# Decoder layer on one core: on TensorE, cross scores of a unit placed ahead of the self values

**Trace summary.** The page is one execution under the profiler, slowest core; times in us unless marked ns, Lnnn a source line. Parts: engine busy times, 40 slices in busy tenths (PEclk is TensorE's granted clock), DMA queues, the critical chain, the costliest instruction groups (busy, mean ns, idle before and its releaser), DMA issues. The chain is left out here.

```text
span 2105.7 us, 57084 instructions
## 1 busy us (share of the span) xinstructions
PE 1502.0 (71%) x19716; PEld 1199.8 (57%) x19716; DVE 1799.7 (85%) x3020; ACT 1252.7 (59%) x2132; POOL 1072.4 (51%) x923
## 2 busy tenths in 40 slices
PE   0289998988988988988898997599995000000599
PEld 0278887877877877877787876244442000000488
DVE  6579998988988988988988997388886899999686
ACT  0157776776776776766777776244443656665232
POOL 4037777776777777766776787200000444444000
PEclk9799999999999999999999998699998555555799
DMA  2134443334334333433333332266665666665796
GB/s 87 43 93 125 120 120 106 118 103 120 117 93 119 117 108 99 119 118 103 115 112 116 116 93 72 71 238 236 239 228 188 215 237 224 237 228 207 260 331 236
DMA packets 285834, 317.38 MB, mean 151 GB/s; under 512 B 52656, under 2 KB 185024, under 8 KB 285632
## 3 DMA queue, kind: packets, MB, share of 16 engines
q1 hardware_dynamic: 264384, 280.77, 41.4%
q10 hardware_dynamic: 21248, 33.56, 4.3%
HBM read 169.62 MB, written 138.15 MB: 146 GB/s over the span
## 5 line engine op out<-in xcount | busy, mean ns | idle before, releaser
L1010 POOL TENSOR_TENSOR self_p_lo<-self_p,self_p_hi 128x512 f16<-128x512 f32 x256 | 296.8, 1159 | 140.3 <-ACT self_p L736 132.1
L1592 PE MATMUL bank<-w_down_t,o_hi 128*128 128x256 f16 x384 | 106.0, 276 | 365.0 <-DVE o_lo L1552 365.0
L996 POOL TENSOR_TENSOR cross_u<-cross_y,cross_mx 128x480 f32<-128x480 f32 x256 | 252.6, 987 | 171.0 <-DVE cross_mx L863 169.3
L1010 POOL TENSOR_TENSOR cross_p_lo<-cross_p,cross_p_hi 120x512 f16<-120x512 f32 x256 | 296.9, 1160 | 6.4 <-ACT cross_p L736 6.3
L1592 PEld LDWEIGHTS bank<-w_down_t,o_hi 128*128 128x128 f16 x384 | 38.0, 99 | 370.2 <-DVE o_lo L1552 365.5
L1397 POOL TENSOR_TENSOR o_prod<-o_g_n,o_sig 128x1536 f32<-128x1536 f32 x32 | 153.9, 4810 | 182.4 <-DVE o_sig L1419 182.4
L844 DVE TENSOR_REDUCE self_mx<-bank 128x4 f32<-128x512 f32 x256 | 174.7, 682 | 37.7 <-PE bank L570 36.7
L734 ACT ACTIVATE self_p_hi<-bank 128x512 f16<-128x512 f32 x256 | 152.6, 596 | 86.6 <-PE bank L604 86.5
L1187 ACT ACTIVATE stage<-bank 128x512 f32<-128x512 f32 x192 | 114.6, 597 | 149.5 <-PE bank L1169 141.8
L734 ACT ACTIVATE cross_p_hi<-bank,shift 120x512 f16<-120x512 f32 x256 | 178.8, 698 | 16.4 <-PE bank L604 16.4
L849 DVE SCALAR_TENSOR_TENSOR self_u<-bank,self_mx 128x512 f32<-128x512 f32 x256 | 176.9, 691 | 11.0
(11 more groups left out here) (202 smaller groups left out, 5508.2 us busy)
## 6 DMA issues: line engine op xcount, KB each, us to landing
raw_scratch<-stage SPq DMA_DIRECT2D x64, 768.0 KB, 3.5
q_stack<-q_scratch SPq DMA_DIRECT2D x192, 128.0 KB, 2.5
o_g_in<-raw_scratch SPq DMA_DIRECT2D x32, 768.0 KB, 4.6
u_in<-raw_scratch SPq DMA_DIRECT2D x32, 768.0 KB, 6.1
o_scratch<-o_sb ACTq DMA_DIRECT2D x32, 768.0 KB, 3.6
o_in<-o_scratch SPq DMA_DIRECT2D x16, 1536.0 KB, 9.7
q_scratch<-q_t SPq DMA_DIRECT2D x64, 256.0 KB, 2.4
x_scratch<-x SPq DMA_DIRECT2D x64, 256.0 KB, 2.2
```

What stands on the lines that cost most here:

```text
L996: pool.tensor_tensor(C.u[:, r, :].rearrange("p (h n) -> p h n", h=HU), C.y[:, r, :].rearrange("p (h n) -> p h n", h=HU), C.mx[:, r, :].uns ...
L1010: pool.tensor_tensor(att_.p_lo[0:n, kk % 4, :], att_.p32[0:n, kk % 2, :], att_.p_hi[0:n, kk % 4, :], ALU.subtract).then_inc(att_.s_lo, 1)
```

**Old kernel.**

| | us |
|---|---|
| median of 3 runs | 2106.1 (2102.34 to 2106.15) |
| the profiled execution's own time | 2107.49 |
| its span | 2105.7 |
| TensorE products busy | 1502.0 (71%) |
| VectorE busy | 1799.7 (85%) |
| ScalarE busy | 1252.7 (59%) |
| GpSimd busy | 1072.4 (51%) |

**Computes.**

```python
# x (32, 256, 256), ctx (32, 120, 256), 16 heads of 16
def attn(q, k, v, mask):                     # per batch and head
    scores = einsum('bhqd,bhkd->bhqk', q, k) * scale
    a = softmax(where(mask, scores, NEG), axis=-1)
    return einsum('bhqk,bhkd->bhqd', a, v)
x = x + attn_self(layernorm(x)) @ Wo + bo    # causal, window of 64
x = x + attn_cross(layernorm(x), ctx) @ Wo + bo
x = x + ffn(layernorm(x))                    # quantised SiLU block, 768 wide
```

**Modification.** In TensorE's list, each slot's cross scores are issued directly behind the self scores; then come the self values and the cross values. The semaphores, their counts and all other engines' lists stay as they are.

```diff
@@ -707,8 +707,8 @@
                     for k in range(UNITS):
                         if it.has(SELF):
                             scores_self(it, k)
+                        scores_cross(it, k)
                         weighted_values(A, it, k)
-                        scores_cross(it, k)
                         weighted_values(C, it, k)
                         for name in JOBS[k]:
                             job(it, name)
```

**After the run.** Change in run time: +0.45%.

The changed kernel takes 2111.5 us (median of 20 runs, 2105.1 to 2120.8) where the kernel before takes 2103.8 us (20 runs, 2096.2 to 2108.8): a ratio of 1.0045, 95% interval 1.0032 to 1.0058. It is slower by 7.7 us by the medians. The two profiled executions are nearer to each other, 2105.7 and 2108.3 us of span, so single sums from the two traces have to be read with care.

The account below looks back on a forecast made before the run. VectorE (712.61 of 800 us busy) was taken as tighter than TensorE (720.72), which is late only at the loop's head. Of at most 14 us removable, 0.6 us survives: 2105 us forecast, 8 in 10 between 2098 and 2111.

Parts of the forecast that it names:

- The mechanism at the loop's head: At the loop's head, earlier cross scores remove at most 14 us of VectorE's wait; about 0.6 us survives.
- nothing else costs: In all other units the 0.38 us of cross products change places with slack work, adding no time.
- The slower side: Self values up to 0.38 us later hold up VectorE once per batch: 12 us added, 2118 us; slower chance 0.15.

**Why the prediction was wrong.**

At each turn of the rolled loop, which holds two batches, TensorE stands still twice, for 1.4 to 2.4 us each time in the two kernels, without waiting for anything that the profile shows: ahead of the first products, and again 30 weight loads later ("the second pause").

**The mechanism at the loop's head was right.** It was said that VectorE's wait for cross scores, 14.7 us in the attention phase, would go and nearly all of it come back, since VectorE next needs ScalarE's high part of the normalised input, and ScalarE waits for TensorE, which hesitates either way. The wait is gone, and the one for ScalarE grew from 0.4 to 10.3 us. The unit in which the second pause lies took 6.59 us on VectorE before and 6.49 us after, mean of 12 turns: as forecast, hardly anything of the wait was won.

**The step that failed was that nothing else costs**: "the change adds no instruction and removes none", and the cross products "change places with work that has slack", since "in all other units VectorE doesn't wait for either kind of scores worth speaking of". The instructions are the same, but not what lies between them. Self scores and self values load weights 64 columns wide, cross scores and cross values 128 wide. The old order kept the 64-wide work together. The new order changes width twice more in each unit, behind products of 256 and of 240 columns, and the weight loads stand idle there: 30.3 us ahead of the cross scores and 34.3 us ahead of the self values in 800 us of the changed kernel, mostly 0.20 us at a time. TensorE's work on a unit's scores and values became 0.24 us longer (1.49 to 1.73 us). The Trainium skill says in "TensorEngine Tiling (Array Packing)", Key Properties, that changing the tiling mode, and not only the tile, drains TensorE. The trace agrees for the two new changes, with 0.20 us at each; at the old change, behind products of 17 columns, it shows no idle time. And VectorE had a second place without slack, which the prediction, looking only for waits for scores, left out: in the second unit of each turn it already waited for the high part of the keys, 11.7 us in the attention phase, and that wait grew to 19.9 us.

**The main cause of the measured slowdown is these two changes of width in each unit.** It is shown best where the second pause is out of the way. With 50 small products ahead of the pipeline, which remove it, the old order took 2071.4 us and the new one 2082.5 us. The new order with its cross scores in two halves of 64 columns, also without the pause, took 2073.7 us. So of 11.1 us, 8.9 us went with the changes of width, and 2.2 us, which is within the runs' uncertainty, are left to the order itself. Two more pairs without the pause have the same sign: an unchanged order with one extra full-width product per unit took 35.8 us more than with two half-width products of as many columns (2098.1 and 2062.4 us), and the changed order took 26.4 us more than the old one where both had those half-width products (2088.8 and 2062.4 us). In the kernels as they are, with the pause, a wait shows it: in 800 us VectorE waited for the keys 6.8 us before, 12.8 us after, and 6.9 us in the changed order with cross scores in halves and the pause in the same place.

**Why so little of it reaches the end.** 192 units in the loop times 0.24 us would be 46 us; but TensorE is mostly ahead. In the two kernels without the second pause the mean time from one self maximum to the next, by its place in the loop, says where it counts: it grew in the first three units of a turn, from 4.40, 3.56 and 3.92 us to 4.67, 3.81 and 4.15 us, behind the pause that remains; all other units together shrank by 0.11 us. That is 0.65 us a turn and 7.8 us in 12 turns (878.5 and 886.3 us for the loop). With the halves the three units are back at 4.45, 3.51 and 3.91 us. TensorE's own waits for VectorE shrank meanwhile from 38.4 to 20.4 us in 800 us: its slack took the rest. Why the gaps of 35.8 and 26.4 us in the other pairs are so much larger, at the same 0.23 us a unit, was not followed up; these kernels have more work on TensorE and so less slack (with the full-width extra product in the old order, the waits for VectorE are 14.1 us).

**What stays open.** In the kernels as they are the difference is 7.7 us by medians. In 800 us TensorE's products stood 19.6 and 17.8 us in the two pauses before the change and 18.7 and 13.0 us after it; that this accounts for 7.7 in place of 11.1 us was only argued. And when the changes of width were taken out of the changed kernel with the pause put back in its place, the time stayed at 2111.3 us. The second unit of a turn came back there (4.04 us against 4.71), but in the profiled execution the pauses were 10.9 us longer (42.6 against 31.7 us); why, and whether they are so in the other executions, isn't known. So a part of the order itself isn't excluded in the presence of the pause. Nor is it without: the old order with cross scores in halves took 2068.5 us, 5.2 us less than the new order in halves, with overlapping intervals.

**The slower side** was said to be self values that come late and hold up VectorE, at 2118 us. That way isn't there: no wait of VectorE for the self values shows, and its wait for the cross values is 1.3 us from 100 to 1250 us of the changed trace. The outcome lay on that side for another reason, half a microsecond above the range, which was too narrow for a cost that was taken for zero.

**What to carry to other kernels.**

Before reordering TensorE's list, read the weight shapes next to each other and count the switches between 64- and 128-wide weights: two more per unit made TensorE's stretch 0.23 to 0.24 us longer in every pair of runs, so keep products of one width together or give the odd ones the same width. Don't judge a switch by the idle time of the weight loads alone: with the order of before in halves it left 0.19 us of it in each unit, and the stretch grew by 0.02 us only. A longer stretch matters only where that engine is late, here in the three units behind the loop's head. And a variant that changes the number of instructions can move a pause at a loop's head by more than the effect under test, so look for that pause in each trace before comparing times.

**What the runs showed that was not expected.**

The second pause hangs on where the loop lies in TensorE's instruction list. Fifty 16-column products ahead of the pipeline, which change nothing in the loop, took it away and with it 34 us of 2105.6 (ratio 0.985, 0.983 to 0.988), far more than the change under study. Variants with more instructions had none (2073.7 us with the cross scores in halves), or had it behind nine weight loads of the turn (2108.4 us with two more products per unit). The Trainium skill, "Runtime: NRT & Kernel Launch", Instruction fetch mechanics, says that instructions are fetched in blocks of 16 KiB and that a taken branch to a block not held stops the engine for a fetch. That a pause comes and goes with instructions placed ahead of the loop agrees; the size of a block was not measured.

More work was faster: with two extra 64-wide products in each unit of the old order the kernel took 2062.4 us, the least of all (ratio 0.979, 0.978 to 0.980). It had neither the second pause nor a change of width behind a long product, but neither had the old order with 50 products ahead (0.985, 0.983 to 0.988). So the extra products themselves went with a gain of some 0.6%; the mean granted clock from 400 to 1200 us was 0.99 against 0.98. Whether the clock is the reason wasn't separated.
